# Local attention with probabilities transposed in 128x128 blocks, and new step lists

### What does this kernel compute?

```python
def local_attention(q, k, v):
    b, h, n, d = q.shape
    w = WINDOW                                    # 32
    nw = n // w
    bq, bk, bv = [t.reshape(b, h, nw, w, d) for t in (q, k, v)]
    bk2, bv2 = (look(bk), look(bv))               # each window with the one before it
    ...
    sim = jnp.einsum('bhwie,bhwje->bhwij', bq, bk2) * QK_SCALE
    sim = jnp.where(mask, -jnp.finfo(sim.dtype).max, sim)
    attn = jax.nn.softmax(sim, -1)
    out = jnp.einsum('bhwij,bhwje->bhwie', attn, bv2)
    return out.reshape(b, h, n, d)

for i in range(DEPTH):                            # 6
    x = attn_layer(shift_tokens(x), Wqkv[i], q_scale[i], k_scale[i], Wo[i]) + x
    x = ffn_layer(shift_tokens(x), ln_g[i], ln_b[i], W1[i], b1[i], W2[i], b2[i]) + x
```

### What does the change do?

A step T now does four transposes of 128x128 in place of eight of 64x128, into one bank, and the steps take banks 2 and 3 in turn, so a T waits for the copy of the T before the last one. The copied tile is laid out with the 128 queries together, and C takes its 64 queries as a slice. The lists START, ORDER and END of all four engines are set anew; of these only a part of ORDER is shown. The lists hold the same steps in another order.

```diff
-        L_PK = [c(2 * 2 * NTS * QS).rearrange("p (r v t n) -> p r v t n", r=2, v=2, t=NTS) for _ in range(4)]
+        L_PK = [c(2 * NTS * P).rearrange("p (v t n) -> p v t n", v=2, t=NTS) for _ in range(4)]
...
         ORDER = {
-            "pe": "0T0 1S0 2P0 0T1 2P1 0T2 2P2 0C0 2P3 0T3 1S1 0C1 2P4 2P5 1S2 2P6 2P7 1S3 2P8 2P9 1T0 2S0 1T1 3P0 3P1 "
-                  "1T2 1C0 1T3 3P2 1C1 3P3 2F0 2S1 2F1 3P4 2F2 3P5 2F3 2S2 3P6 2F4 3P7 2F5 2F6 3P8 2S3 3P9 2F7",
-            "act": "0F6 0X2 1P8 1P9 0X3 0T0 2P0 0T1 2P1 0T2 1X0 2P2 2P3 0D0 0T3 2R 2P4 2P5 1X1 2P6 2P7 1X2 2P8 2P9 1T0 "
-                  "1X3 0D1 1T1 3P0 1T2 3P1 1T3 1D0 3P2 1D1 3P3 3R 2X0 2F1 3P4 3P5 2X1 2F3 2F4 3P6 3P7 2F5",
+            "pe": "0T0 1S0 2P0 0T1 2P1 0C0 2P2 2P3 0T2 0T3 1S1 2P4 0C1 2P5 1S2 2P6 2P7 1S3 2P8 2P9 1T0 2S0 3P0 1T1 3P1 "
+                  "1T2 1T3 3P2 1C0 1C1 3P3 2F0 2S1 2F1 3P4 2F2 3P5 2F3 3P6 2S2 2F4 2F5 3P7 2F6 2S3 3P8 3P9 2F7",
+            "act": "0F6 0X2 1P8 1P9 0T0 0X3 2P0 0T1 1X0 2P1 2P2 2P3 0T2 0T3 0D0 2R 0D1 2P4 2P5 1X1 2P6 2P7 1X2 2P8 2P9 "
+                   "1X3 1T0 3P0 1T1 1T2 1T3 3P1 3P2 1D0 1D1 3P3 3R 2X0 2F1 3P4 3P5 2X1 2F3 2F4 3P6 3P7 2F5",
...
                 elif what == "T":
 
                     pe.wait_ge(p_nrm, k + 1)
-                    if k:
-                        pe.wait_ge(p_pte, k)
+                    if k > 1:
+                        pe.wait_ge(p_pte, k - 1)
                     for c in range(2 * NTS):
-                        for r in range(2):
-                            mm = pe.transpose(PS[:, PT_BANK + r, sub(c, QS)], L_P[n][half(r), c // NTS, c % NTS, :], IDF[half(r), half(r)])
+                        mm = pe.transpose(PS[:, PT_BANK + k % 2, sub(c, P)], L_P[n][:, c // NTS, c % NTS, :], IDF[:, :])
                     mm.then_inc(p_pt, 1)
...
                                     mm = pe.matmul(PS[half(v), PV_BANK + n, j * TS + t * P + r * QS:j * TS + t * P + (r + 1) * QS], values,
-                                                   L_PK[2 * n + j][:, r, v, t, :], start=True, stop=True, skip_group_check=True)
+                                                   L_PK[2 * n + j][:, v, t, sub(r, QS)], start=True, stop=True, skip_group_check=True)
...
-                    act.activation(L_PK[n].rearrange("p r v t n -> p r (v t n)"), PS[:, PT_BANK:PT_BANK + 2, 0:2 * NTS * QS],
-                                   ACT.Copy).then_inc(p_pte, 1)
+                    act.activation(L_PK[n].rearrange("p v t n -> p (v t n)"), PS[:, PT_BANK + k % 2, :], ACT.Copy).then_inc(p_pte, 1)
```

### What does the profiler show before the change?

The page is one execution under the profiler, slowest core; times in us unless marked ns, Lnnn a source line. Parts: engine busy times, 40 slices in busy tenths (PEclk is TensorE's granted clock), DMA queues, the critical chain, the costliest instruction groups (busy, mean ns, idle before and its releaser), DMA issues.

```text
span 830.2 us, 18503 instructions; the slowest of 8 cores (823.0 to 830.2 us)
## 1 busy us (share of the span) xinstructions
PE 765.8 (92%) x7183; PEld 520.7 (63%) x7184; DVE 571.1 (69%) x1172; ACT 522.2 (63%) x951; POOL 366.8 (44%) x469
## 2 busy tenths in 40 slices
PE   8999898899899999999999999999988999999998
PEld 6664476556565656565655656565666788765677
DVE  2869555788878887888788878887862534348332
ACT  1654323677777777777777777777773666525453
POOL 3044305675747475757575757575741000200000
PEclk9999998999999999999999999999996999999999
DMA  7600000211113111311132132212052100410000
GB/s 181 202 2 0 1 1 0 58 59 58 28 43 100 58 27 52 91 58 27 52 90 59 27 78 64 58 28 77 21 160 72 46 0 1 154 50 1 2 1 6
DMA packets 21553, 43.52 MB, mean 52 GB/s; under 512 B 7677, under 2 KB 10972, under 8 KB 20060
## 3 DMA queue, kind: packets, MB, share of 16 engines
q1 hardware_dynamic: 21468, 42.36, 17.7%
HBM read 31.21 MB, written 0.13 MB: 38 GB/s over the span
## 4 chain that ended last, share of the span: by engine, by line
PE 60%; DVE 14%; ACT 10%; issue 10%; POOL 5%; DMA 0%; DVEq 0%; ACTq 0%; SPq 0%; POOLq 0%
PE PS L1028 11%; PE PS L1005 6%; PE PS L1516 5%; PE PS L1527 5%; PE PS L160 4%; DVE ARENA L1200 4%; ACT L1079 2%; PE PS L1064 2%; PE PS L988 2%; ACT ARENA L1136 2%; PE PS L978 2%; PE PS L1037 2%; PE PS L1065 2%; POOL ARENA L1271 2%; PE PS L117 2%
## 5 line engine op out<-in xcount | busy, mean ns | idle before, releaser
L1271 POOL TENSOR_TENSOR ARENA<-ARENA 128x256 f32<-128x256 f32 x192 | 135.1, 728 | 77.0 <-DVE ARENA L1200 77.0
L1028 PE MATMUL PS<-WQKV,Y 128*128 128x512 f32 x288 | 154.1, 629 | 9.2 <-DVE ARENA L1200 5.8
L144 POOL TENSOR_TENSOR LN_R<-LN_S,NHALF 128x2 f32<-128x2 f32 (+1 forms) x32 | 21.5, 676 | 242.0 <-DVE LN_S L139 241.9
L1200 DVE TENSOR_TENSOR ARENA<-PS,ARENA 128x1024 f32<-128x1024 f32 x96 | 117.2, 1220 | 11.8 <-ACT ARENA L1122 11.7
L1258 POOL TENSOR_TENSOR ARENA<-ARENA 128x384 f32<-128x384 f32 x96 | 78.4, 827 | 63.3 <-DVE ARENA L1167 63.3
L1278 POOL TENSOR_TENSOR ARENA<-ARENA 128x512 f32<-128x512 f32 x96 | 97.1, 1042 | 4.5 <-ACT ARENA L1115 3.9
L1122 ACT ACTIVATE ARENA<-PS 128x512 f32<-128x512 f32 x96 | 57.3, 597 | 60.5 <-PE PS L1028 60.5
L1005 PEld LDWEIGHTS PS<-ARENA,MOEW 128*64 128x64 f32 x1536 | 51.0, 143 | 28.3 <-ACT ARENA L1084 27.0
L1547 ACT ACTIVATE ARENA<-PS,M_B 128x256 f32<-128x256 f32 x96 | 44.9, 473 | 35.9 <-PE PS L1516 35.8
L1084 ACT ACTIVATE ARENA<-PS 128x512 f32<-128x512 f32 x96 | 57.4, 597 | 13.6 <-PE PS L988 13.6
L1158 DVE TENSOR_REDUCE ARENA<-PS 128x4 f32<-128x384 f32 x96 | 52.0, 541 | 19.8 <-PE PS L978 19.0
(11 more groups left out here) (342 smaller groups left out, 1527.8 us busy)
## 6 DMA issues: line engine op xcount, KB each, us to landing
WQKV<-L1F_qkv SPq DMA_DIRECT2D x12, 768.0 KB, 5.0
MOEW<-MOEW SPq DMA_DIRECT2D x36, 256.0 KB, 3.3
MOEW<-L2F_w SPq DMA_DIRECT2D x4, 1024.0 KB, 7.3
MOEW<-L3F_w SPq DMA_DIRECT2D x4, 1024.0 KB, 6.0
WO<-L1F_wo SPq DMA_DIRECT2D x6, 512.0 KB
W<-L1F_w SPq DMA_DIRECT2D x6, 341.0 KB
MOEW<-MOEW SPq DMA_DIRECT2D x12, 128.0 KB, 3.2
MOEW<-L0F_g SPq DMA_DIRECT2D x1, 1024.0 KB, 9.3
```

The lines of the kernel that those rows point to most:

```text
L1028: pe.matmul(PS[:, proj_bank(p), :], tokens(i % NS)[:, t * P:(t + 1) * P], W_QKV[:, g, q, :], start=True, stop=True).then_inc(p_proj, 1)
L1200: dve.tensor_tensor(L_T12[p % 2].rearrange("p k (h d) -> p k h d", h=8), raw, both, ALU.mult).then_inc(p_t12, 1)
L1271: ins = pool.tensor_tensor(qk[:, :, v, :], t1[:, :, v, :], t2[:, :, 1 - v, :], ALU.add)
```

### How fast was the old version?

| | us |
|---|---|
| median of three runs | 836.22 (833.59 to 854.62) |
| the profiled execution | 832.09 |
| its span on the slowest core | 830.2 (cores 823.0 to 830.2) |
| PE busy | 765.8 (92%) |
| DVE busy | 571.1 (69%) |
| ACT busy | 522.2 (63%) |
| POOL busy | 366.8 (44%) |

### What was predicted before the run?

The prediction took TensorE to bound the local attention and summed 5 us for transposes, -7.5 us for step C's wait and -5.5 us for other waits to about -8 us, hence 828 us, between 814 and 842.

### Did it help?

Run time went down by 1.5%.

The changed kernel takes 821.44 us (median, 821.31 to 823.59) beside 835.96 us before; the medians lie 14.5 us apart. The ratio is 0.9854 with a 95% interval of 0.9821 to 0.9886, that is about 12 us less. The profiled execution took 821.31 us beside 832.09, with a span of 819.5 beside 830.2 us on the slowest core.

The account below looks back on a forecast made before the run.

Parts of the forecast that it names:

- TensorE bounds the stage, and only its waits can be won: Local attention, 41.0 us pass: TensorE busy 37.78 us, so better order wins at most 3.2 us a pass, some 32 us.
- The wait of step C is gone, worth 7.5 us: Step C's wait for ScalarE's copy of the transposed probabilities goes: 0.75 us times ten passes, 7.5 us won.
- Half of the waits of the scores and of the projections' transposes goes, worth 5.5 us: Scores waiting for VectorE, projections' transposes for an eviction: 1.1 us a pass, half won by the new order, 5.5 us.
- The 128x128 transposes add 5 us: Transposes of the probabilities: a step goes from 0.39 to 0.44 us, 96 steps, about 5 us added.
- The end of the stage counts for nothing: Stretch around the stage's end, losing 4.9 us of TensorE's time: no gain counted, its list only shuffles the same dependent steps.
- The way to a slower end: Adjacent projections P2 and P3 lean on VectorE: 2 us of waits a pass plus transposes' 5 us, about 861 us.

### Why the prediction held, and where its steps missed

The kernel was forecast at 828 us, between 814 and 842, faster by 8 us. It takes 821.44 us beside 835.96, ratio 0.9854 (0.9821 to 0.9886), so the gain of about 12 us is larger than the forecast one. Below, T is the step that transposes the probabilities, C the one that multiplies them with the values, and a pass is one run through the list ORDER.

**The main cause.** The new order of the ten passes takes waits away from TensorE, which bounds this stage: a pass of the step list fell from 40.88 to 40.03 us, 8.5 us in ten passes. TensorE's busy time in a pass stayed at 37.8 and 37.7 us; its idle time fell from 3.1 to 2.3 us. Waits of 0.74 us, of step C for ScalarE's copy of the transposed probabilities, and of 0.40 us, of the scores for VectorE, are gone; 0.3 us came back as new waits of the feed-forward, the projections and their transposes. The new transposes and the second bank under the old lists left the pass at 40.8 us; the new lists without a second bank made it 42.0 (old transposes) or 42.1 us (new ones), since T steps that stand side by side then wait 0.8 us each for the copy. So the lists bring the gain, and the second bank is what lets them. The 128x128 transposes, whose step fills one bank where the old one filled half of two, make room for that second bank and bring nothing themselves: with the old lists TensorE was busy for 37.7 us a pass with them and 37.8 without, and with the new lists and one bank a pass took 42.1 us with them and 42.0 without. No run gave the old transposes a second buffer, say in the free halves of their two banks, so that the new shape is needed for it is not shown.

**TensorE bounds the stage, and only its waits can be won.** Right: the busy time of a pass did not move, 37.8 and 37.7 us.

**The wait of step C is gone, worth 7.5 us.** Right in size: 0.74 us a pass became 0.00, 7.4 us in ten passes. The forecast credited the second bank and a projection that now stands between the last T and its C. The wait is gone under the new lists without the second bank too; there the T steps wait instead, 1.66 us a pass. And it left out ScalarE's list, which before had another copy of 0.59 us ahead of the one that C waited for, and now has it behind. Whether that or the projection takes the wait away was not tried apart.

**Half of the waits of the scores and of the projections' transposes goes, worth 5.5 us.** Wrong in its parts and in its sum. The two were taken at 1.1 us a pass together, from a window that held three waits of the scores where two passes have two: 0.7 us in two passes and not 1.0, so 0.95 us a pass. The scores' wait went almost wholly (0.42 to 0.02 us a pass), the one of the projections' transposes not at all (0.64 to 0.69). The step left out that a new order makes waits of its own: the feed-forward waits 0.23 us a pass more, the projections 0.05. Net of these, all waits but step C's gave 0.8 us in ten passes, not 5.5.

**The 128x128 transposes add 5 us.** This was the step with the wrong mechanism: they were taken to cost TensorE more, as old and new ones alike push 512 columns a step and the new ones took longer elsewhere in the kernel. The T steps did get longer by that: 3.21 to 3.69 us a pass. But TensorE's busy time did not, since the price of a step also lies in the one behind it. Before, the eight transposes of 64 rows ran two at a time (the two of a pair start within 10 ns of each other, the second pair of a step mostly 111 ns after the first, and the further ones 60 to 64 ns apart; a 128x128 transpose follows the last one after 109 ns), so the 512 columns were not the reason for their like durations: the old ones gained by running in pairs and lost it again in switching the array's tiling. A projection behind a 64-row T step ended 627 ns after it with its first matmul, and 432 ns behind a 128x128 one. The Trainium skill, "TensorEngine Tiling (Array Packing)", Key Properties, has both sides: tiles run in parallel, and a change of tiling mode drains TensorE; the traces agree with the first by the two starts within 10 ns, and the 0.2 us fit the second. With the transposes and banks changed alone, T cost 0.59 us a pass more and the projections 0.59 us less, which is nothing; in the full change the projections, step C and the scores together became 0.6 us a pass cheaper against the 0.5 us of T (step C's 0.2 us of it came with the new lists and the old transposes as well).

**The sum.** -8 us was forecast and the passes gave -8.5. This agreement is luck, as two misses cancel: 5 us of cost that did not come, and 5 us of other waits that were not won.

**The end of the stage counts for nothing.** Right in that the new lists for its start and end bring no gain: with the new ORDER and the old START and END the kernel took 817.7 and 819.8 us. The 12 us of the result are more than the passes' 8.5. In the profiled executions the spans differ by 10.6 us in the mean of the cores (826.7 and 816.1 us), and the rest lies ahead of the stage, in code that did not change: the first projection starts 2.0 us earlier in the mean of the cores (131.5 and 129.5 us). On the cores of one execution it starts between 128.2 and 133.9 us before, and between 127.7 and 132.0 after. A late core of the kernel before (133.3 us), by busy time from 0 to 135 us (start, end and length, busy PE, PEld, DVE, ACT and POOL; the third number from the end is the granted clock):

```profile
0.00:135.00 135.00, 124.68 (x677) 84.22 (x679) 81.84 (x177) 51.60 (x105) 39.34 (x55) 0.97 0.22 60
```

and the earliest one (128.2 us):

```profile
0.00:135.00 135.00, 120.19 (x688) 78.47 (x690) 86.94 (x183) 53.43 (x109) 42.77 (x60) 1.00 0.20 60
```

The late core had some of its matmuls at the lower of TensorE's two clocks (1.2 and 2.4 GHz), the early one hardly any. That is a part of it only: on the slowest core of the changed kernel the first projection starts at 131.1 us at a granted clock of 1.00. Two other kernels with the same code ahead of the stage started at 131.8 us in the mean of their cores (the new lists with the old transposes) and 128.7 (the changed kernel with one bank). So these 2 us are taken as scatter that is not the change's; what else sets them was not tried. What makes up the last 1.5 us or so of the 12 stays open.

**The way to a slower end.** The forecast named two projections (P2 and P3), now side by side, as what might wait for VectorE, 2 us a pass. It did not come: the projections wait 0.67 us a pass in place of 0.62.

### What carries over to other kernels?

Where one engine bounds a stage, split its time in a pass into work and waits, and judge a new order by the waits alone, the new ones among them. Give an instruction that depends on what stands ahead of it (here TensorE's tiling) the price of the pair and not its own: a shorter step can make the next one longer by the same amount. A second buffer and an order that uses it are one change: either alone brought nothing here, or a loss.

### What did the runs show of the hardware that was not expected?

Switching TensorE from a split to the whole array cost about 0.2 us for an f32 projection of 512 columns (627 ns from end to end against 429 to 432). Transposes of 64 rows ran two at a time, the later pairs of a step 60 to 64 ns apart, where 128x128 ones followed one another after 109 ns; both are figures at a granted clock of 1.00.
